# 64-wide attention: two score banks and two projection banks, the subtraction of the low parts one slot later, and softmax sums inverted and applied two units at a time

## The chip, the cores and the metric

The kernel runs on one core of a Trainium2 chip. The metric is the device time of one execution in microseconds (us). The five engines of the core each work through an instruction list of their own, in order: TensorE (PE; its weight loads are listed as PEld), VectorE (DVE), ScalarE (ACT), GpSimd (POOL) and SyncE (SP, which issues DMAs). They wait for each other with counting semaphores: `then_inc` adds one when an instruction is done, `wait_ge` holds an engine until a count is reached. PSUM, into which TensorE writes, has eight banks of 512 f32 columns on 128 partitions.

## The reference, cut to what matters

Four blocks follow one another with residual additions: a linear attention with decay, a feed-forward block with Walsh-Hadamard transforms, a softmax attention with heads of 16, and a last layer of which the first half is a causal attention with heads of 64 and the second a mixture of experts. The change touches the causal attention alone (x is 4 x 512 x 256, 32 query heads, 8 key heads):

```python
h = _rms(x, ln_w)
q = (h @ wq).reshape(B, S, NHEADS, HEAD_DIM)
k = (h @ wk).reshape(B, S, KVHEADS, HEAD_DIM)
v = (h @ wv).reshape(B, S, KVHEADS, HEAD_DIM)
q, k = _rope(q, k)
g = NHEADS // KVHEADS
k = jnp.repeat(k, g, axis=2)
v = jnp.repeat(v, g, axis=2)
scores = jnp.einsum('bqhd,bkhd->bhqk', q, k) / np.float32(np.sqrt(HEAD_DIM))
scores = jnp.where(causal[None, None], scores, jnp.float32(-1e+30))
attn = jax.nn.softmax(scores, -1)
o = jnp.einsum('bhqk,bkhd->bqhd', attn, v).reshape(B, S, NHEADS * HEAD_DIM)
x = x + o @ wo
```

## The kernel before

The causal attention runs in 32 rounds, one for each sequence (4) and key head (8). A round has four query heads and four row tiles of 128 queries, so 16 *units*, a unit being one head of one row tile. The row tiles go from the last to the first, so units 0 to 3 have 512 keys, 4 to 7 have 384, 8 to 11 have 256 and 12 to 15 have 128. A written table, `WIDE`, says what goes with each unit: its key is the slot 0 to 15, its entries are operations (kind, round offset, index), offset 1 being work for the next round and -1 what is left of the one before. Every engine walks the same list, `("scores", 0, slot)` and then the table's entries of the slot, and does its own part of each operation, in that order. `steady` is the list of a middle round; `first`, `last` and `drain` are the parts of it that exist at the ends. The loops of PE, DVE and ACT hold two rounds in a turn (`Fori` over pairs), that of POOL one.

The operations, by the line on which the profile shows them:

- scores: PE multiplies queries and keys, two instructions, into a score bank (L1776). DVE adds the mask and takes the negated row maximum, writing the scores to SBUF (the custom instruction L1033, after a small memset L1030). ACT takes the exponential with the row sums (L1406), held until the next slot or the next turn or values operation. DVE inverts the sum of the unit two before (`invert`, L1015), and POOL multiplies that unit's probabilities by it in place (`normalise`, L656). `behind` is that distance, 2.
- turn: PE transposes the probabilities of four heads for one key tile (L1786); DVE (even) or ACT (odd) copies them out (L1041, L1419). values: PE multiplies with v (L1798); after the last key tile ACT copies the result (L1432).
- project: PE multiplies with the output weights (L1807), DVE adds to the residual (L1046).
- qkv: PE projects one row tile of the next round (L1817); DVE does the rotary embedding in three products and copies v (`rope`, L1001 to L1008); POOL adds the two parts (L667).
- split: f32 is used as a sum of two fp32r parts. ACT casts the high part (L1440, one instruction for q and one for k), DVE subtracts it from the whole (L1052, again two instructions; both of its inputs lie in SBUF).
- turn_qk: PE transposes the parts of q and k (L1829), after the subtraction of that tile; ACT copies them into `wide_q` and `wide_k` (L1398).

The score banks are three: `SBANK = (0, 1, 2)`, taken in turn, so that PE may be two units ahead of the maximum (`units_in_use`). project and qkv share one bank, `YBANK = 7`: each waits until DVE has emptied it after the one before (semaphore `yb`). Transposes of q and k have bank 6, those of the probabilities 3 and 4, values 5.

Of the kernel before, what the change touches and what calls it, by code (L numbers as in the profile page):

```python
# [5 lines left out]
ALU = mybir.AluOpType  # L6
# [6 lines left out]
P = 128  # L13
D = 256
# [60 lines left out]
def two_layers(nc, x_in, slope, W_qkvu, W_out0, SU_ug, SU_dp, Wscale_ug, Wscale_dp, W_up, W_gate, W_down,  # L75
               Wq1, Wk1, Wv1, Wo1, ln_w, ff_ln_w, wq, wk, wv, wo, wg, w1, w3, w2, consts, out):
    ctx = ExitStack()
    with ctx:
# [209 lines left out]
        class Attention:  # L288
# [78 lines left out]
        def projected_at(slot, offset):  # L367
# [26 lines left out]
        def prologue(pieces):  # L394

            ops = [("stage", 0, 0)]
            for t in range(TB + 1):
                if t < TB:
                    ops.append(("qkv", 0, t))
                if t >= 1:  # L400
                    ops.append(("split", 0, t - 1))
                    ops += [("turn_qk", 0, pieces * (t - 1) + i) for i in range(pieces)]
            return ops
# [10 lines left out]
        SBANK, PTBANK, OBANK, MBANK, YBANK = (0, 1, 2), (3, 4), 5, 6, 7  # L414
# [207 lines left out]
        def _(pool):  # L622
# [26 lines left out]
            def pool_work(at, ops, it):  # L649


                def normalise(rnd, m):
                    pool.wait_ge(at.sem["inv"], rnd * at.units + m + 1)
                    n = P * at.keys(at.row_of(m))
                    p = at.prob(m)[:, 0:n]
                    nc.gpsimd.tensor_tensor(p, p, rinv[:, m:m + 1].to_broadcast([P, n]), ALU.mult).then_inc(at.sem["norm"], 1)  # L656

                for kind, d, a in ops:
                    n = it + d
                    if kind == "scores":  # L660
# [8 lines left out]
                if ops is at.windows["drain"]:  # L669
                    for m in range(at.units - at.behind, at.units):  # L670
                        normalise(it - 1, m)
# [106 lines left out]
        def _(v):  # L778
# [213 lines left out]
            def rope(at, n, t, v_dst):  # L992
# [3 lines left out]
                src = bank[YBANK][:, 0:320].rearrange("p (h d) -> p h d", d=hd)  # L996
# [8 lines left out]
                vp = bank[YBANK][:, 320:384]  # L1005
# [4 lines left out]
            def dve_work(at, ops, it, par, b, res):  # L1010


                def invert(rnd, m):
                    v.wait_ge(at.sem["exp"], rnd * at.units + m + 1)
                    nc.vector.reciprocal(rinv[:, m:m + 1], rowsum[:, m:m + 1]).then_inc(at.sem["inv"], 1)  # L1015

                if ops is at.windows["drain"]:
                    for m in range(at.units - at.behind, at.units):
                        invert(it - 1, m)
                for kind, d, a in ops:  # L1020
                    n = it + d
                    n0 = n * len(at.steps)
                    if kind == "scores":
# [11 lines left out]
                        if a >= at.behind:  # L1035
                            invert(n, a - at.behind)
                        elif reached(n):
                            invert(n - 1, at.units + a - at.behind)
# [3 lines left out]
                    elif kind == "project":  # L1042
# [3 lines left out]
                        nc.vector.tensor_tensor(rows, rows, bank[YBANK][:, None, 0:D], ALU.add).then_inc(at.sem["yb"], 1)  # L1046
# [204 lines left out]
        def _(act):  # L1251
# [148 lines left out]
            def act_work(at, ops, it, par, all_xT, b):  # L1400
# [9 lines left out]
                for kind, d, a in ops:  # L1410
# [26 lines left out]
                    elif kind == "split":  # L1437
# [117 lines left out]
        def _(pe):  # L1555
# [204 lines left out]
            def pe_work(at, ops, it, par, n_y, w_qkv, w_out):  # L1760

                for kind, d, a in ops:
# [3 lines left out]
                    if kind == "scores":  # L1766
# [6 lines left out]
                        if reached(n * at.units + a - at.units_in_use(a)):  # L1773
# [298 lines left out]
```

## Time and profile before

| | |
|---|---|
| time, median of 3 runs | 2133.78 us (2124.33 to 2141.91) |
| profiled execution | 2130.15 us, its span 2128.3 us |
| mean granted clock of TensorE | 0.941 |
| busy: PE, PEld, DVE, ACT, POOL | 85%, 57%, 59%, 52%, 42% of the span |
| the 32 rounds | from about 835 us to 1760 us of the span |

Busy time of PE is modelled: matmuls overlap, and each has a tail after its columns have streamed (four instructions of L1817 of 0.486 us each take 1.46 us together, so one starts every 0.325 us). So a PE that is busy is not a PE at its peak. A timeline row gives the start, how long the row's instructions took together, the engine, line, operation, result and operands, how many instructions it merges, and in brackets the idle time of the engine before it and what ended that.

### The profile page before, as it was taken

What the parts mean: (1) busy time and instruction counts of PE and PEld (TensorE: products, weight loads), DVE (VectorE), ACT (ScalarE), POOL (GpSimd) and SP (SyncE); (2) the same over time, 40 slices, a digit from 0 to 9 for tenths busy, and PEclk for the clock granted to TensorE, in tenths of its full rate; (3) what the DMA queues carried; (4) which work ended last, traced back from release to release, by engine and by line L of the source; (5) the groups of instructions that cost most, each with busy time, mean ns of one, the idle gap of its engine ahead of it and who ended that gap; (6) DMA issues with size and microseconds to landing.
All of it is one profiled execution on the core that took longest, in us unless ns stands there. A gap on an engine that the chain in (4) does not pass through costs nothing.

```text
span 2128.3 us, 36840 instructions
## 1 busy us (share of the span) xinstructions
PE 1799.8 (85%) x10666; PEld 1208.9 (57%) x10666; DVE 1248.9 (59%) x4282; ACT 1100.4 (52%) x2758; POOL 899.3 (42%) x1013
## 2 busy tenths in 40 slices
PE   4989899868787745999999999999999994799994
PEld 2656678733333323666666666666666663555552
DVE  5674454446686745666766666766666766622222
ACT  3324243235565423666666667666666672244442
POOL 3991000111221002545554445554445552588884
PEclk9989899958999987999999999999999996899997
DMA  5000020000001010000000000000000005455557
GB/s 150 1 1 1 1 60 1 0 0 1 1 1 40 0 43 1 1 1 1 1 1 1 1 1 0 0 1 1 1 1 1 1 0 199 140 83 84 82 83 165
DMA packets 61420, 61.34 MB, mean 29 GB/s; under 512 B 13136, under 2 KB 58320, under 8 KB 61264
## 3 DMA queue, kind: packets, MB, share of 16 engines
q0 software_dynamic: 15360, 20.98, 6.3%
q1 hardware_dynamic: 45904, 38.65, 5.6%
q8 instruction: 52, 0.85, 0.2%
q14 instruction: 104, 0.85, 0.1%
HBM read 40.48 MB, written 19.14 MB: 28 GB/s over the span
## 4 chain that ended last, share of the span: by engine, by line
PE 45%; issue 18%; DVE 17%; ACT 13%; POOL 3%; DMA 1%; DVEq 1%; SPq 0%; ACTq 0%; POOLq 0%
PE banks L1807 4%; PE banks L1995 3%; ACT wide_x L1440 3%; PE banks L1817 3%; PE banks L1871 3%; PE banks L1621 3%; PE banks L1846 2%; PE banks L1798 2%; PE banks L1776 2%; POOL wdT L724 2%; DVE wide_x L1052 2%; PE banks L1683 2%; ACT wugT L1454 2%; ACT wdT L1406 2%; PE banks L1913 2%
## 5 line engine op out<-in xcount | busy, mean ns | idle before, releaser
L1776 PE MATMUL banks<-wide_k,wide_q 128*128 128x512 f32 (+3 forms) x1024 | 320.1, 395 | 0.5 <-ACT wide_k L1398 0.5
L656 POOL TENSOR_TENSOR wugT<-wugT,con 128x512 f32<-128x512 f32 (+1 forms) x256 | 236.2, 934 | 119.2 <-DVE con L1015 119.2
L1406 ACT ACTIVATE wugT<-wugT,con 128x512 f32<-128x512 f32 (+1 forms) x256 | 170.5, 666 | 98.6 <-DVE con L1033 96.3
L1817 PE MATMUL banks<-late,xnT 128*128 (+1 forms) x512 | 196.5, 507 | 20.1 <-DVE xn L1046 16.4
L1776 PEld LDWEIGHTS banks<-wide_k,wide_q 128*128 128x128 f32 x1024 | 172.9, 191 | 52.5 <-issue 13.6
L1062 DVE TENSOR_REDUCE con<-banks 128x2 f32<-128x1024 f32 x128 | 154.6, 1213 | 67.6 <-PE banks L1859 66.6
L667 POOL TENSOR_TENSOR attn<-attn 128x320 f32<-128x320 f32 x128 | 111.2, 869 | 159.9 <-DVE attn L1003 159.3
L1052 DVE TENSOR_TENSOR wide_x<-attn,wide_x 128x256 fp32r<-128x256 f32 (+1 forms) x256 | 102.6, 441 | 119.4 <-ACT wide_x L1440 119.4
L1798 PE MATMUL banks<-attn 128*64 128x256 f32 x1280 | 169.5, 390 | 3.6 <-DVE attn L1041 3.6
L1033 DVE CUSTOM_DVE_ANT_0 wugT<-banks,wide_mask 128x512 f32<-128x512 f32 (+1 forms) x256 | 157.9, 617 | 6.9 <-issue 6.9
L1995 PE MATMUL banks<-w,late 128*128 x320 | 156.3, 611 | 2.4 <-issue 1.5
L1829 PE MATMUL banks<-ident_r,wide_x 128*128 128x128 f32 x768 | 112.7, 257 | 50.6 <-DVE wide_x L1052 45.8
L1237 DVE TENSOR_TENSOR late<-late,banks 128x256 f32<-128x256 f32 x80 | 33.7, 421 | 195.7 <-ACT late L1543 168.6
L1807 PE MATMUL banks<-late,attn 128*128 (+1 forms) x512 | 139.7, 395 | 8.4 <-DVE attn L1008 7.4
L738 POOL DMA_INDIRECT y_rows<-xnT,scatter_at x80 | 127.0, 1587 | 34.5 <-issue 22.3
L1786 PE MATMUL banks<-con,wugT 128*128 128x128 f32 x896 | 138.9, 278 | 0.5 <-POOL wugT L656 0.5
L1817 PEld LDWEIGHTS banks<-late,xnT 128*128 128x128 f32 x512 | 88.7, 193 | 81.3 <-issue 34.4
L1829 PEld LDWEIGHTS banks<-ident_r,wide_x 128*128 128x128 f32 x768 | 84.1, 141 | 73.1 <-ACT wide_k L1398 25.5
L656 POOL TENSOR_TENSOR attn<-attn,con 128x128 f32<-128x128 f32 x128 | 51.1, 399 | 170.3 <-DVE con L1015 170.3
L1419 ACT ACTIVATE attn<-banks 128x512 f32<-128x512 f32 x160 | 94.4, 590 | 41.0 <-PE banks L1786 41.0
L1798 PEld LDWEIGHTS banks<-attn 128*64 128x64 f32 x1280 | 79.2, 136 | 63.2 <-issue 24.9
L1454 ACT ACTIVATE wugT<-banks 128x1024 f32<-128x1024 f32 x86 | 88.0, 1023 | 48.7 <-PE banks L1846 48.2
(312 smaller groups left out, 4211.8 us busy)
## 6 DMA issues: line engine op xcount, KB each, us to landing
w<-in_L_ffn_w_dram SPq DMA_DIRECT2D x32, 256.0 KB, 6.1
late<-in_L_ffn_w_dram SPq DMA_DIRECT2D x16, 256.0 KB, 6.2
y_rows<-wqkv1T SPq DMA_DIRECT2D x1, 2176.0 KB, 7.9
x<-in_L_attn_x_dram SPq DMA_DIRECT2D x4, 512.0 KB, 9.1
late<-in_L_ffn_wq_dram SPq DMA_DIRECT2D x2, 1024.0 KB, 7.5
late<-in_L_ffn_wo_dram SPq DMA_DIRECT2D x1, 2048.0 KB, 8.1
h_rows<-wugT SPq DMA_DIRECT2D x1, 2048.0 KB, 7.0
y_rows<-x SPq DMA_DIRECT2D x1, 2048.0 KB, 13.2
```

Of the source, the lines that this page charges most:

```text
L656: nc.gpsimd.tensor_tensor(p, p, rinv[:, m:m + 1].to_broadcast([P, n]), ALU.mult).then_inc(at.sem["norm"], 1)
L1033: nc.vector.tensor_tensor_reduce(at.prob(a)[:, 0:kk], sc, wide_mask[:, S - kk:S], -1.0, 3.0e38, ALU.add, ALU.min, negmax[:, a:a + 1]).then ...
L1052: ins = nc.vector.tensor_tensor(dst(1), whole, high, ALU.subtract)
L1062: nc.vector.tensor_reduce(n_max[:, s % 4, j // 4, j % 4, :], banks[1 + pair % 2][:].rearrange("p (e n) -> p e n", e=2), AX, ALU.max, negat ...
L1406: nc.scalar.activation(at.prob(m)[:, 0:n], at.prob(m)[:, 0:n], ACT.Exp, bias=negmax[:, m:m + 1], scale=-1.0, accum_out=rowsum[:, m:m + 1]) ...
L1776: ins = nc.tensor.matmul(sbank[:, 0:keys], wide_q[:, side, i, qcols], wide_k[:, side, w, 0:keys], start=(w == 0), stop=(w == 1))
L1786: ins = nc.tensor.transpose(bank[PTBANK[a % 2]][:, P * i:P * i + P], at.prob(4 * q + i)[:, P * k:P * k + P], ident)
L1798: ins = nc.tensor.matmul(bank[OBANK][HD64 * e:HD64 * e + HD64, 0:D], wide_v[:, side, k, :], pT.rearrange("p (c e n) -> p e c n", e=2, n=P) ...
L1807: ins = nc.tensor.matmul(bank[YBANK][:, 0:D], at.onT[:, a % ring, P * c:P * c + P], w_out(n, c), start=(c == 0), stop=(c == chunks - 1))
L1817: ins = nc.tensor.matmul(bank[YBANK][:, 0:QKV], xnT[:, c, P * wide_tile(a):P * wide_tile(a) + P], w_qkv(n, c), start=(c == 0), stop=(c == ...
L1829: ins = nc.tensor.transpose(bank[MBANK][:, P * h:P * h + P].bitcast(F32R), src[:, t % 2, z + P * h:z + P * h + P], ident_r[:])
L1995: ins = nc.tensor.matmul(bank[j % 2], m_xT[:, j % 2, c, :], w13[:, bass.ds(e, 1), c, :, :].rearrange("p e i d -> p (e i d)"), start=(c == ...
```

## The change

Five edits to the 64-wide attention.

1. `SBANK` becomes `(0, 1)`: unit n uses bank n % 2, and PE waits for the maximum of the unit two before.
2. `YBANK` becomes `(7, 2)`: project and qkv alternate between the two, and in the steady rounds each waits for the last use but one (`n_y - spare`, `spare` = 1). In the other windows the waits are as before.
3. `split` is divided into `high` (ACT, in the old place) and `low` (DVE, as the first table entry of the next slot): from slots 4, 7, 10, 12 to slots 5, 8, 11, 13.
4. `invert` takes two units at a time, in odd slots, after the maximum of the slot.
5. `normalise` takes the same two units in one instruction, `[128, 2, n]`, and the turns wait for pairs.

```diff
+            def pair_of_probs(self, pair):
+                slot = 2 * pair % RING
+                src, first = (most_probs, 0) if slot < 8 else (more_probs, 8) if slot < 12 else (self.probs, 12)
+                return src[:, slot - first:slot - first + 2, :]
+
             def sbank(self, unit):
 
-                return SBANK[1 if unit == self.units - 1 else unit % 3]
-
-            def units_in_use(self, unit):
-
-                return 1 if unit in (1, self.units - 1) else 2
+                return SBANK[unit % 2]
+
+            def ybank(self, kind, a):
+
+                order = [(k, e) for k, _d, e in self.windows["steady"] if k in ("qkv", "project")]
+                return bank[YBANK[(order.index((kind, a)) + 1) % 2]]
...
-                4: [("project", -1, 2), ("split", 1, 0)],
-                5: [("values", -1, 9), ("qkv", 1, 1)],
+                4: [("project", -1, 2), ("high", 1, 0)],
+                5: [("low", 1, 0), ("values", -1, 9), ("qkv", 1, 1)],
                 6: [("turn_qk", 1, 0)],
-                7: [("project", -1, 3), ("turn_qk", 1, 1), ("turn", 0, 0), ("split", 1, 1)],
-                8: [("turn", 0, 1), ("qkv", 1, 2)],
+                7: [("project", -1, 3), ("turn_qk", 1, 1), ("turn", 0, 0), ("high", 1, 1)],
+                8: [("low", 1, 1), ("turn", 0, 1), ("qkv", 1, 2)],
                 9: [("turn_qk", 1, 2), ("turn", 0, 2)],
-                10: [("turn_qk", 1, 3), ("turn", 0, 3), ("split", 1, 2), ("qkv", 1, 3)],
-                11: [("turn", 0, 4)],
+                10: [("turn_qk", 1, 3), ("turn", 0, 3), ("high", 1, 2), ("qkv", 1, 3)],
+                11: [("low", 1, 2), ("turn", 0, 4)],
                 12: [("turn_qk", 1, 4), ("turn", 0, 5), ("values", 0, 0), ("values", 0, 1), ("values", 0, 2), ("values", 0, 3),
-                     ("split", 1, 3)],
-                13: [("turn_qk", 1, 5), ("turn", 0, 6)],
+                     ("high", 1, 3)],
+                13: [("low", 1, 3), ("turn_qk", 1, 5), ("turn", 0, 6)],
...
-        SBANK, PTBANK, OBANK, MBANK, YBANK = (0, 1, 2), (3, 4), 5, 6, 7
+        SBANK, PTBANK, OBANK, MBANK, YBANK = (0, 1), (3, 4), 5, 6, (7, 2)
...
-                def normalise(rnd, m):
-                    pool.wait_ge(at.sem["inv"], rnd * at.units + m + 1)
-                    n = P * at.keys(at.row_of(m))
-                    p = at.prob(m)[:, 0:n]
-                    nc.gpsimd.tensor_tensor(p, p, rinv[:, m:m + 1].to_broadcast([P, n]), ALU.mult).then_inc(at.sem["norm"], 1)
+                def normalise(rnd, pair):
+                    pool.wait_ge(at.sem["inv"], rnd * (at.units // 2) + pair + 1)
+                    n = P * at.keys(at.row_of(2 * pair))
+                    p = at.pair_of_probs(pair)[:, :, 0:n]
+                    nc.gpsimd.tensor_tensor(p, p, rinv[:, 2 * pair:2 * pair + 2].unsqueeze(2).to_broadcast([P, 2, n]),
+                                            ALU.mult).then_inc(at.sem["norm"], 1)
...
-                        if a >= at.behind:
-                            normalise(n, a - at.behind)
-                        elif reached(n):
-                            normalise(n - 1, at.units + a - at.behind)
+                        if a % 2 and a > at.behind:
+                            normalise(n, (a - at.behind) // 2)
+                        elif a % 2 and reached(n):
+                            normalise(n - 1, at.units // 2 - 1)
...
-                def invert(rnd, m):
-                    v.wait_ge(at.sem["exp"], rnd * at.units + m + 1)
-                    nc.vector.reciprocal(rinv[:, m:m + 1], rowsum[:, m:m + 1]).then_inc(at.sem["inv"], 1)
+                def invert(rnd, pair):
+                    v.wait_ge(at.sem["exp"], rnd * at.units + 2 * pair + 2)
+                    nc.vector.reciprocal(rinv[:, 2 * pair:2 * pair + 2], rowsum[:, 2 * pair:2 * pair + 2]).then_inc(at.sem["inv"], 1)
...
-                    elif kind == "split":
+                    elif kind == "low":
                         v.wait_ge(at.sem["hi"], n * TB + a + 1)
                         for dst, high, whole in parts(at, a):
                             ins = nc.vector.tensor_tensor(dst(1), whole, high, ALU.subtract)
...
-                        if reached(n * at.units + a - at.units_in_use(a)):
-                            pe.wait_ge(at.sem["max"], n * at.units + a - at.units_in_use(a))
+                        if reached(n * at.units + a - 1):
+                            pe.wait_ge(at.sem["max"], n * at.units + a - 1)
...
                         pe.wait_ge(at.sem["o_sb"], n * TB + a + 1)
-                        pe.wait_ge(at.sem["yb"], n_y)
+                        pe.wait_ge(at.sem["yb"], n_y - spare)
```

Left out of it: the same two forms in the drain window, the bank's name where it is read or written (`at.ybank(...)` for `bank[YBANK]`), ACT's `high` in place of `split`, and the waits of qkv (`n_y - spare`) and of the turns (`2 * q + 2` pairs).

## Rows read from the trace of the kernel before

**Rows 1.** Busy time by stretch, two rounds: stretch, us, busy us (instructions) by engine, clock

```profile
1212.22:1242.20 29.98, 27.16 (x171) 19.46 (x170) 19.97 (x97) 20.13 (x59) 14.64 (x20) 1.00 0.00 1
1242.20:1270.55 28.35, 26.85 (x171) 19.50 (x170) 19.87 (x97) 20.01 (x59) 14.64 (x20) 1.00 0.00 1
```

**Rows 2.** Who waited for whom: us in total, times, longest us

```profile
DVE wide_x L1052 <- ACT wide_x L1440: 119.4, 125, 2.7
...
PE banks L1829 <- DVE wide_x L1052: 45.8, 67, 2.4
...
PE banks L1817 <- DVE xn L1046: 16.4, 14, 1.3
...
PE banks L1807 <- DVE attn L1008: 7.4, 30, 0.3
```

**Rows 3.** Timeline, slot 2 of two successive rounds, TensorE and VectorE

```profile
1214.35 0.82 PE L1776 MATMUL banks<-wide_k,wide_q 128*128 128x512 f32 x2
1214.59 0.69 DVE L1033 CUSTOM_DVE_ANT_0 wugT<-banks,wide_mask 128x512 f32<-128x512 f32 x1
1217.78 1.55 PE L1817 MATMUL banks<-late,xnT 128*128 x4 [1.12 <-DVE xn L1046]
...
1246.20 1.55 PE L1817 MATMUL banks<-late,xnT 128*128 x4
```

**Rows 4.** Timeline, slots 4 to 7 of the first of these rounds

```profile
1221.23 2.04 POOL L656 TENSOR_TENSOR wugT<-wugT,con 128x512 f32<-128x512 f32 x2
1221.80 0.42 DVE L1046 TENSOR_TENSOR xn<-xn,banks 128x256 f32 x1
1222.47 1.28 DVE L1052 TENSOR_TENSOR wide_x<-attn,wide_x 128x256 fp32r<-128x256 f32 x2 [0.24 <-ACT wide_x L1440]
1224.25 0.46 PE L1829 MATMUL banks<-ident_r,wide_x 128*128 128x128 f32 x4
1225.38 1.13 PE L1807 MATMUL banks<-late,attn 128*128 x4 [0.25 <-DVE attn L1008]
```

**Rows 5.** Timeline, ahead of the rounds: the subtraction and an addition on GpSimd

```profile
815.54 1.28 DVE L1052 TENSOR_TENSOR wide_x<-attn,wide_x 128x256 fp32r<-128x256 f32 x2
815.57 1.10 POOL L667 TENSOR_TENSOR attn<-attn 128x320 f32<-128x320 f32 x1 [1.87 <-DVE attn L1003]
```

**Rows 6.** Timeline, slots 10 to 12 of the first round

```profile
1231.00 1.46 PE L1817 MATMUL banks<-late,xnT 128*128 x4
1232.98 0.62 DVE L1052 TENSOR_TENSOR wide_x<-attn,wide_x 128x256 fp32r<-128x256 f32 x2 [1.32 <-ACT wide_x L1440]
1233.53 0.48 DVE L1001 TENSOR_TENSOR attn<-banks,con 128x320 f32<-128x320 f32 x1
1233.74 0.53 PE L1829 MATMUL banks<-ident_r,wide_x 128*128 128x128 f32 x4 [0.43 <-DVE wide_x L1052]
1234.53 0.42 DVE L1033 CUSTOM_DVE_ANT_0 wdT<-banks,wide_mask 128x256 f32<-128x256 f32 x1
1234.55 0.87 POOL L667 TENSOR_TENSOR attn<-attn 128x320 f32<-128x320 f32 x1 [2.17 <-DVE attn L1003]
```

**Rows 7.** Timeline, slots 12 to 14 of the first round

```profile
1234.66 1.95 PE L1798 MATMUL banks<-attn 128*64 128x256 f32 x16
1237.10 0.62 ACT L1440 ACTIVATE wide_x<-attn 128x256 fp32r<-128x256 f32 x2
1238.51 0.53 PE L1829 MATMUL banks<-ident_r,wide_x 128*128 128x128 f32 x4 [0.72 <-DVE wide_x L1052]
```

**Rows 8.** Groups by form, GpSimd, 860 to 1728 us: count | busy us, mean ns

```profile
L656 POOL TENSOR_TENSOR wugT<-wugT,con 128x512 f32<-128x512 f32 x120 | 123.5, 1040 | 59.5 <-DVE con L1015 59.5
...
L656 POOL TENSOR_TENSOR wdT<-wdT,con 128x256 f32<-128x256 f32 x118 | 72.3, 613 | 64.6 <-DVE con L1015 64.4
```

**Rows 9.** Busy time by stretch, ahead of the rounds; PE is first, the clock third from last

```profile
819.80:823.20 3.40, 0.56 (x5) 0.40 (x4) 2.28 (x6) 0.43 (x1) 1.10 (x1) 1.00 0.00 0
823.20:826.60 3.40, 3.18 (x6) 1.43 (x6) 0.00 (x0) 1.05 (x4) 0.00 (x0) 0.51 0.00 0
```

More of the change, by code:

```diff
@@ L400, in prologue @@
                 if t >= 1:
-                    ops.append(("split", 0, t - 1))
+                    ops += [("high", 0, t - 1), ("low", 0, t - 1)]
                     ops += [("turn_qk", 0, pieces * (t - 1) + i) for i in range(pieces)]
@@ L669, in pool_work @@
                 if ops is at.windows["drain"]:
-                    for m in range(at.units - at.behind, at.units):
-                        normalise(it - 1, m)
+                    normalise(it - 1, at.units // 2 - 1)
             pool.wait_ge(f0["y"], 2 * B)
@@ L995, in rope @@
                 hd, h = at.hd, t % 2
-                src = bank[YBANK][:, 0:320].rearrange("p (h d) -> p h d", d=hd)
+                src = at.ybank("qkv", t)[:, 0:320].rearrange("p (h d) -> p h d", d=hd)
                 first_of = lambda name: mid(name)[0] + wide_tile(t) * hd
@@ L1004, in rope @@
                                         ALU.mult).then_inc(at.sem["rope"], 1)
-                vp = bank[YBANK][:, 320:384]
+                vp = at.ybank("qkv", t)[:, 320:384]
                 if reached(n - 1):
@@ L1010, in dve_work @@
             def dve_work(at, ops, it, par, b, res):
-                def invert(rnd, m):
-                    v.wait_ge(at.sem["exp"], rnd * at.units + m + 1)
-                    nc.vector.reciprocal(rinv[:, m:m + 1], rowsum[:, m:m + 1]).then_inc(at.sem["inv"], 1)
+                def invert(rnd, pair):
+                    v.wait_ge(at.sem["exp"], rnd * at.units + 2 * pair + 2)
+                    nc.vector.reciprocal(rinv[:, 2 * pair:2 * pair + 2], rowsum[:, 2 * pair:2 * pair + 2]).then_inc(at.sem["inv"], 1)
                 if ops is at.windows["drain"]:
-                    for m in range(at.units - at.behind, at.units):
-                        invert(it - 1, m)
+                    invert(it - 1, at.units // 2 - 1)
                 for kind, d, a in ops:
@@ L1034, in dve_work @@
                                                        negmax[:, a:a + 1]).then_inc(at.sem["max"], 1)
[L1035 to L1038, printed above, removed]
+                        if a % 2 and a > at.behind:
+                            invert(n, (a - at.behind) // 2)
+                        elif a % 2 and reached(n):
+                            invert(n - 1, at.units // 2 - 1)
                     elif kind == "turn" and a % 2 == 0:
@@ L1045, in dve_work @@
                         rows = res[:, bass.ds(b(n) * TB + r, 1), :]
-                        nc.vector.tensor_tensor(rows, rows, bank[YBANK][:, None, 0:D], ALU.add).then_inc(at.sem["yb"], 1)
+                        nc.vector.tensor_tensor(rows, rows, at.ybank("project", a)[:, None, 0:D], ALU.add).then_inc(at.sem["yb"], 1)
                     elif kind == "qkv":
                         rope(at, n, a, wide_v[:, (par + d) % 2, wide_tile(a), :])
-                    elif kind == "split":
+                    elif kind == "low":
                         v.wait_ge(at.sem["hi"], n * TB + a + 1)
@@ L1760, in pe_work @@
             def pe_work(at, ops, it, par, n_y, w_qkv, w_out):
+                spare = 1 if ops is at.windows["steady"] else 0
                 for kind, d, a in ops:
@@ L1780, in pe_work @@
                         q, k = at.steps[a]
-                        pe.wait_ge(at.sem["norm"], n * at.units + 4 * q + 4)
+                        pe.wait_ge(at.sem["norm"], n * (at.units // 2) + 2 * q + 2)
                         evac = at.sem[("pt_dve", "pt_act")[a % 2]]
@@ L1806, in pe_work @@
                         for c in range(chunks):
-                            ins = nc.tensor.matmul(bank[YBANK][:, 0:D], at.onT[:, a % ring, P * c:P * c + P], w_out(n, c),
+                            ins = nc.tensor.matmul(at.ybank("project", a)[:, 0:D], at.onT[:, a % ring, P * c:P * c + P], w_out(n, c),
                                                    start=(c == 0), stop=(c == chunks - 1))
@@ L1814, in pe_work @@
                         if reached(n_y):
-                            pe.wait_ge(at.sem["yb"], n_y)
+                            pe.wait_ge(at.sem["yb"], n_y - spare)
                         for c in range(DC):
-                            ins = nc.tensor.matmul(bank[YBANK][:, 0:QKV], xnT[:, c, P * wide_tile(a):P * wide_tile(a) + P], w_qkv(n, c),
+                            ins = nc.tensor.matmul(at.ybank("qkv", a)[:, 0:QKV], xnT[:, c, P * wide_tile(a):P * wide_tile(a) + P], w_qkv(n, c),
                                                    start=(c == 0), stop=(c == DC - 1))
```

2 lines of the change are left out of this document (1 added, 1 removed).

## The prediction

> **What bounds the kernel now.** I read the share of each engine first, then the stretch of the 32 rounds, then who waits for whom there, and last the timelines of two successive rounds, slot by slot. The stretches show that a turn of the loop is 58.3 us, 30.0 for one round and 28.35 for the other, with TensorE busy 54.0 of it and the other four engines a half to two thirds [rows 1]. No engine is full: each round is a chain of hand-overs, and PE idles about 2 us in it at its own waits. The list of waits names them: for the subtraction of the low parts (L1829 behind L1052, 45.8 us), for the projection bank after a residual addition (L1817 behind L1046, 16.4) and after a rotary embedding (L1807 behind L1008, 7.4) [rows 2]. Above these stands VectorE's own wait for ScalarE's cast, 119.4 us in 125 times. That last number is the one to distrust: VectorE is not the bound, and its idle time counts only where PE waits for what is queued behind it.
>
> So the change is worth what it does at four places of a round: slot 2, slots 5 to 7, slot 12 and slot 14. Elsewhere PE runs without a wait, and a place that gets later moves all that follows.
>
> **Slot 2: the second projection bank, the third score bank.** In the round with the loop jump VectorE begins its first maximum late, at 1214.59, and qkv starts at 1217.78 after waiting for the residual addition [rows 3]. With a second bank that wait is gone. But the scores of unit 2, which started at 1214.35, now need the maximum of unit 0, at 1214.59 + 0.69 = 1215.28; a hand-over to PE takes 0.14 (below, [rows 6]), with a weight load in front I take 0.28, so 1215.56. Then an estimated 0.55 for the scores (the row's 0.82 less its overlap and tail) and 0.9 for two values operations, of which four take 1.95 [rows 7]: qkv at 1217.0 instead of 1217.78, a gain of 0.77. In the other round qkv starts at 1246.20, right behind its values [rows 3], and gains 0.1 at most. Mean: **-0.4 us** a round; bounds -0.1 (the score bank eats it) and -0.9 (all of the loop round's 1.56 gone).
>
> **Slots 5 to 7: what the moved subtraction meets.** This is the step on which the forecast turns. The subtraction reads two tensors from SBUF. Free of GpSimd it takes 0.62 us for its two instructions [rows 6]. In slot 4 it takes 1.28: GpSimd is normalising from 1221.23 to 1223.27, and the subtraction, begun at 1222.47, is done at 1223.75, half a microsecond after GpSimd [rows 4]. Ahead of the rounds the order is the other: the subtraction begins at 815.54, GpSimd's addition 0.03 later; the addition takes 1.10 where it takes 0.87 alone [rows 6], and the pair of subtractions 1.28, ending at 816.82, 0.15 after GpSimd's 816.67 [rows 5]. Read together: one of the two engines has the way to itself for a whole instruction, and GpSimd gets in between the two subtractions. The maxima and copies, which read PSUM, show no such thing.
>
> The Trainium skill says the same ("SBUF — State Buffer", section "Who interferes with whom"): a VectorE instruction with two SBUF inputs and a GpSimd one that reads SBUF exclude each other for a whole instruction, and the first to issue wins. By that rule, with each subtraction asking separately, the sum below stands; by a lock that VectorE kept over both, it would be that of the second rival.
>
> In slots 5, 11 and 13 the table now puts the subtraction directly behind `invert`, and `invert` is what releases GpSimd's normalisation. And the normalisation is twice as long: from 1.040 us for 512 columns and 0.613 for 256 [rows 8], 0.19 + 1.67 ns a column, so a pair takes 1.90 (512 keys) or 1.04 (256). The collision, seen once a round before, is built in three times.
>
> Slot 5: pair 0 is normalised from 1221.23 to 1223.1. VectorE now does the maximum of unit 5 after the addition (1221.80 + 0.42 [rows 4]), inverts, and asks for the subtraction before 1223. Pair 1 is released in the same moment, so GpSimd goes on until 1225.0, and the second subtraction ends 0.28 later, at 1225.3. PE restarts 0.14 after a subtraction's end (1233.60 to 1233.74 [rows 6]), so turn_qk at 1225.45 instead of 1224.25. project then follows in 0.8 instead of 1.13, since its wait of 0.25 for the bank is gone: 1226.27 instead of 1225.38 [rows 4]. **+0.9**; bounds -0.35 (no collision: the wait for the bank alone) and +1.3.
>
> Slot 8 has no `invert` ahead of its subtraction; pair 2 (384 keys, 1.47 us) is done by then, with about 0.1 us to spare. Nothing.
>
> **Slot 12: the subtraction behind the rotary embedding.** Before, VectorE waits 1.32 us for the cast, subtracts from 1232.98 to 1233.60, and then does the rotary embedding of qkv 3, which PE had ended at 1232.46; PE's turn_qk starts at 1233.74, 1.28 after that end [rows 6]. After, VectorE's order is: rotary embedding (from 1232.51), maximum of unit 11 (1.00 later, 0.42 long [rows 6]), inversion, subtraction at 1233.94 at the earliest. Without any collision turn_qk is at 1233.94 + 0.62 + 0.14 = 1234.70, already **0.96 later**: the wait that VectorE saves is given back by PE. With it, GpSimd's addition for qkv 3 starts 1.02 after the rotary embedding (1234.55 against 1233.53) and takes 0.87 [rows 6], so it runs to 1234.4, pair 4 to 1235.44, the second subtraction to 1235.7: turn_qk at 1235.85. **+2.1**; bounds +0.96 and +2.3, and +1.3 if only the addition is waited for.
>
> **Slot 14.** PE's values end at 1234.66 + 1.95 = 1236.61, the copy and the cast follow on ScalarE (1237.10, 0.62 long), the subtraction and turn_qk at 1238.51, 1.90 behind the values [rows 7]. After, the copy no longer queues behind a late exponential: the cast can end about 0.2 earlier, at 1237.55. But in that time VectorE has done unit 13's maximum and inverted pair 5, so GpSimd starts 1.04 us at about 1237.5; then 0.28 and 0.21 for the two subtractions and 0.14: 1239.15. **+0.65**; bounds -0.2 and +0.8.
>
> **What costs or brings nothing.** Half the inversions (0.16 us each) and half of GpSimd's fixed 0.19: neither engine is the bound, GpSimd's being busy 14.6 of a round [rows 1]. The later end of a pair's first unit is covered, as turns 0, 4 and 7 come two slots after; turn 4 has about 0.1 us left, and past that every tenth costs 3 us in all. The two score banks delay PE only in slot 2 of the loop round; elsewhere the maximum of two units before is done half a microsecond or more ahead.
>
> **The clock.** Ahead of the rounds PE was busy 0.56 of 3.4 us, waiting for the rest, and the 3.4 us after that ran at a granted 0.51, that is 1.2 GHz [rows 9]; within the rounds, with a longest pause of 1.12, the clock is 1.00 [rows 1, 3]. After the change a round has one pause of about 2.5 us (slot 12) and two of 1.2 to 1.5. A fall costs at most half of its 3.4 us, 1.7, and nothing where PE would have waited anyway. I take one a round at half of that, **+0.85**; bounds 0 and two falls, +3.4.
>
> **Sum.** -0.4 + 0.9 + 2.1 + 0.65 + 0.85 = +4.1 us a round; 31 rounds prepare a next one, so +127 us. On the profiled execution that is 2130.15 + 127 = 2257; the median shown lies 3.6 above it, so 2261, I say 2260.
>
> **The rivals.** *The collision doesn't decide*: VectorE gets both subtractions in, or GpSimd is late enough. Then -0.4 - 0.35 + 0.96 - 0.2 = 0.0 a round, 2134; with the addition waited for in slot 12, +0.35, 2145. For it: three of a round's four subtractions ran free before. Against: the two orders in rows 4 and 5, and that `invert` now stands next to the subtraction. *Faster*: the subtraction is where the chain hangs, and moving it frees PE of its waits. It decides if the subtractions of slots 11 and 13 end before PE comes to turn_qk; then the three waits of rows 2, 45.8 + 16.4 + 7.4 = 70 us, go: 2064. Against: VectorE's list puts the rotary embedding of slot 10 ahead, which starts when PE hands it qkv 3, 1.28 us before PE wants the subtraction. *The clock*: without a fall the likeliest is 2235, with two a round 2313.
>
> **How the numbers follow.** Collision and slot 12 as above, with the clock between its bounds: 0.78, and 2180 to 2325 as its own range. No collision, 2134 to 2145: 0.13. Faster: 0.09. The low bound reaches into the second case, 2130; the high is two falls a round and a little. About 1% (21 us) is what a measurement can tell from no change: slower by more than that 0.78, within 0.13, faster 0.09.
>
> **What would show it.** Right: L1052 in slots 5, 11 and 13 at 1.2 to 2.5 us, ending just behind a row of L656; L1052's idle time behind L1440 mostly gone; PE's wait at L1829 two to three times as long; qkv of slot 2 without a wait; 1.9 us for L656 on 512 keys; granted clock under 1.00 in the rounds. Wrong: subtractions at 0.62 behind the inversion, or rounds of 58 us a turn or less. Then the step on the collision, or the order in slot 12, has failed.

## The result, and the profile after

The change makes the kernel slower: 2276.69 us median of 4 runs (2275.3 to 2284.73) against 2137.85 (2124.33 to 2143.62, 4 runs), a ratio of 1.0667 with a 95% interval of 1.0607 to 1.0726. The profiled execution took 2276.07 us, 146 more than that of before. The forecast was 2260, slower.

The page of after: its engines, the instruction queue, and two of its costliest groups:

```profile
PE 1853.6 (82%) x10666; PEld 1244.4 (55%) x10666; DVE 1339.1 (59%) x4026; ACT 1100.5 (48%) x2758; POOL 868.2 (38%) x757
...
q14 instruction: 33, 0.27, 0.0%
...
L1835 PE MATMUL banks<-ident_r,wide_x 128*128 128x128 f32 x768 | 117.5, 265 | 166.6 <-DVE wide_x L1057 163.7
...
L1057 DVE TENSOR_TENSOR wide_x<-attn,wide_x 128x256 fp32r<-128x256 f32 (+1 forms) x256 | 207.7, 850 | 10.9 <-ACT wide_x L1445 10.4
```

What answers to [rows 2]: VectorE's wait for the cast has shrunk from 119.4 us to 10.4, as the edit meant. In its place the subtraction itself (now L1057) is busy 207.7 us, and TensorE waits 163.7 us for it where it waited 45.8. VectorE has done 256 instructions fewer and is busy 90 us longer.

The three places, in a round that no fall of the clock disturbs (from 1210.58 us). Slot 5, timeline of VectorE, GpSimd and TensorE:

```profile
1219.12 0.16 DVE L1021 RECIPROCAL con<-con 128x2 f32<-128x2 f32 x1
1219.20 2.80 DVE L1057 TENSOR_TENSOR wide_x<-attn,wide_x 128x256 fp32r<-128x256 f32 x2
...
1217.93 3.93 POOL L662 TENSOR_TENSOR wugT<-wugT,con 128x1024 f32<-128x1024 f32 x2
...
1222.13 0.53 PE L1835 MATMUL banks<-ident_r,wide_x 128*128 128x128 f32 x4 [1.23 <-DVE wide_x L1057]
```

GpSimd normalises pairs 0 and 1 one after the other, 1217.93 to 1221.86; the two subtractions, asked for at 1219.20, end at 1222.00, 0.14 behind GpSimd. Slot 11:

```profile
1229.04 0.81 PE L1823 MATMUL banks<-late,xnT 128*128 x2
...
1229.88 0.49 DVE L1007 TENSOR_TENSOR attn<-banks,con 128x320 f32<-128x320 f32 x1 [0.89 <-PE banks L1823]
...
1231.31 1.78 DVE L1057 TENSOR_TENSOR wide_x<-attn,wide_x 128x256 fp32r<-128x256 f32 x2
...
1230.91 0.86 POOL L674 TENSOR_TENSOR attn<-attn 128x320 f32<-128x320 f32 x1 [1.06 <-DVE attn L1009]
1231.73 1.22 POOL L662 TENSOR_TENSOR wdT<-wdT,con 128x512 f32<-128x512 f32 x1
...
1233.23 0.53 PE L1835 MATMUL banks<-ident_r,wide_x 128*128 128x128 f32 x4 [2.42 <-DVE wide_x L1057]
```

qkv 3 ends at 1229.85, the rotary embedding starts 0.03 later, and the subtraction comes 1.43 after that, as worked out. It ends at 1233.09, 0.14 behind the pair's normalisation (1232.95), and PE, idle for 2.42 us, goes on at 1233.23: 3.38 after the end of qkv 3, where it was 1.28 [rows 6]. Slot 13:

```profile
1237.15 1.34 DVE L1057 TENSOR_TENSOR wide_x<-attn,wide_x 128x256 fp32r<-128x256 f32 x2 [0.26 <-ACT wide_x L1445]
...
1236.97 1.04 POOL L662 TENSOR_TENSOR wdT<-wdT,con 128x512 f32<-128x512 f32 x1 [4.02 <-DVE con L1021]
...
1238.62 0.53 PE L1835 MATMUL banks<-ident_r,wide_x 128*128 128x128 f32 x4 [1.34 <-DVE wide_x L1057]
```

Here GpSimd is first by 0.18 us and runs to 1238.01. The first subtraction ends 0.28 behind that, and the second follows it freely. Three rounds by stretch, answering to [rows 1]; clock third from last:

```profile
1210.58:1242.31 31.73, 26.74 (x171) 19.57 (x170) 22.78 (x89) 20.07 (x59) 13.67 (x12) 1.00 0.00 0
1277.18:1310.48 33.30, 28.31 (x172) 20.43 (x170) 22.79 (x89) 20.20 (x59) 13.67 (x12) 0.95 0.00 0
1242.31:1277.18 34.87, 29.90 (x171) 21.18 (x170) 22.78 (x89) 19.96 (x59) 13.67 (x12) 0.90 0.00 0
```

The same work takes 31.73, 33.30 or 34.87 us with no, one or two falls of the granted clock to 1.2 GHz, each lasting 3.4 us: 1.57 us of time for each fall. Rounds no longer alternate between 28.35 and 30.0 by the turn of the loop.

For comparing the kernels, the path of TensorE through a round, in us, worked out from the start and end of its operations in each trace. It is a mean over 28 middle rounds; column 1 has the rounds without and with the turn of VectorE's loop apart where they differ.

```
kernel               start of  qkv 0 to   project  end of    turn_qk  values   turn_qk  round  falls in
                     qkv 0     project    to end   qkv 3 to  slot 12  to       slot 14         28 rounds
                               of slot 7  of qkv 3 turn_qk   to end   turn_qk  to next
                                                   slot 12   values   slot 14  round
before               4.0, 5.6  7.63       7.07     1.29      2.87     1.89     3.65     29.20   0
after                3.89      8.45       6.93     3.38      4.26     2.52     4.26     33.70  35
e1_subtract_first    3.89      7.00       7.09     2.54      3.90     1.80     3.65     29.86  19
e2_subtract_back     3.89      7.42       7.33     1.23      2.87     1.89     3.64     28.28   0
e3_move_only         4.0, 5.7  7.90       7.53     2.96      3.80     2.13     3.65     32.81  19
e4_single_units      3.9, 4.9  7.74       7.43     2.96      3.43     2.10     3.65     31.69  10
e5_pairs_only        3.89      7.54       7.20     1.23      2.87     1.90     3.64     28.29   0
e6_banks_only        3.9, 4.95 7.56       7.08     1.29      2.87     1.90     3.65     28.76   0
e7_longer_list       3.9, 4.9  7.42       7.34     1.23      2.87     1.90     3.65     28.81   0
e8_busy_pauses       3.89      8.38       6.92     3.33      2.88     2.45     3.64     31.48   0
e9_subtract_placed   3.89      7.42       7.15     1.20      2.87     1.62     3.64     27.80   0
e10_write_only       3.89      7.00       6.95     2.54      3.98     1.80     3.64     29.81  20
```

### The profile page after: what moved, and what is told of

The parts are those of the page before. It is cut to its first block, busy times and chain, and to the rows that moved or that the text cites. A ratio compares the mean times of both kernels' runs of the same rounds, so it can differ in the third digit from the quotient of the medians.

```text
span 2273.9 us, 36088 instructions
## 1 busy us (share of the span) xinstructions
PE 1853.6 (82%) x10666; PEld 1244.4 (55%) x10666; DVE 1339.1 (59%) x4026; ACT 1100.5 (48%) x2758; POOL 868.2 (38%) x757
## 4 chain that ended last, share of the span: by engine, by line
PE 62%; DVE 17%; issue 10%; ACT 5%; POOL 4%; DMA 2%; SPq 0%; DVEq 0%; ACTq 0%; POOLq 0%
PE banks L1804 8%; DVE wide_x L1057 7%; PE banks L1823 6%; PE banks L1792 5%; PE banks L1813 5%; PE banks L1782 5%; PE banks L1835 4%; PE banks L1877 2%; PE banks L1626 2%; PE banks L2001 2%; PE banks L1852 2%; POOL wdT L730 2%; PE banks L1688 2%; ACT wugT L1459 2%; PE banks L1897 2%
## 5 line engine op out<-in xcount | busy, mean ns | idle before, releaser
L1835 PE MATMUL banks<-ident_r,wide_x 128*128 128x128 f32 x768 | 117.5, 265 | 166.6 <-DVE wide_x L1057 163.7
L662 POOL TENSOR_TENSOR wugT<-wugT,con 128x768 f32<-128x768 f32 (+1 forms) x128 | 219.3, 1724 | 12.8 <-DVE con L1021 12.8
L1057 DVE TENSOR_TENSOR wide_x<-attn,wide_x 128x256 fp32r<-128x256 f32 (+1 forms) x256 | 207.7, 850 | 10.9 <-ACT wide_x L1445 10.4
L1804 PE MATMUL banks<-attn 128*64 128x256 f32 x1280 | 210.4, 471 | 0.0
L1403 ACT ACTIVATE wide_q<-banks 128x512 fp32r<-128x512 f32 x128 | 76.5, 597 | 197.1 <-PE banks L1835 197.1
L1792 PE MATMUL banks<-con,wugT 128*128 128x128 f32 x896 | 146.0, 287 | 0.7 <-POOL wugT L662 0.7
L1804 PEld LDWEIGHTS banks<-attn 128*64 128x64 f32 x1280 | 99.1, 166 | 77.7 <-issue 59.0
L662 POOL TENSOR_TENSOR wdT<-wdT,con 128x512 f32<-128x512 f32 x64 | 72.4, 1131 | 169.6 <-DVE con L1021 169.5
L662 POOL TENSOR_TENSOR attn<-attn,con 128x256 f32<-128x256 f32 x64 | 39.2, 612 | 223.5 <-DVE con L1021 223.5
```

Source lines behind the costliest of these rows:

```text
L662: nc.gpsimd.tensor_tensor(p, p, rinv[:, 2 * pair:2 * pair + 2].unsqueeze(2).to_broadcast([P, 2, n]), ALU.mult).then_inc(at.sem["norm"], 1)
L1057: ins = nc.vector.tensor_tensor(dst(1), whole, high, ALU.subtract)
L1792: ins = nc.tensor.transpose(bank[PTBANK[a % 2]][:, P * i:P * i + P], at.prob(4 * q + i)[:, P * k:P * k + P], ident)
L1804: ins = nc.tensor.matmul(bank[OBANK][HD64 * e:HD64 * e + HD64, 0:D], wide_v[:, side, k, :], pT.rearrange("p (c e n) -> p e c n", e=2, n=P) ...
L1835: ins = nc.tensor.transpose(bank[MBANK][:, P * h:P * h + P].bitcast(F32R), src[:, t % 2, z + P * h:z + P * h + P], ident_r[:])
```

## The experiments

**e1_subtract_first.** The theory was that the inversion ahead of the subtraction lets GpSimd in; the rivals were the order alone, and the banks. So the two change places:

```diff
                         if a % 2 and a > at.behind:
-                            invert(n, (a - at.behind) // 2)
+                            pending = n, (a - at.behind) // 2
...
+                        if pending is not None and not (follow is not None and follow[0] == "low"):
+                            invert(*pending)
+                            pending = None
...
                     elif kind == "low":
                         v.wait_ge(at.sem["hi"], n * TB + a + 1)
                         for dst, high, whole in parts(at, a):
                             ins = nc.vector.tensor_tensor(dst(1), whole, high, ALU.subtract)
                         ins.then_inc(at.sem["qk"], 1)
+                        if pending is not None:
+                            invert(*pending)
+                            pending = None
```

> The kernel after, with one thing turned round on VectorE: in slots 5, 11 and 13 the subtraction (L1057 of after) comes ahead of the inversion, so that the pair's normalisation on GpSimd is released behind it and not ahead of it. Theory (the subtraction and the normalisation exclude each other): the second subtraction of slot 5 no longer waits for pair 1, that of slot 11 waits for GpSimd's addition alone, that of slot 13 is free at 0.62 us; turn_qk of slot 12 starts about 2.5 us after the end of qkv 3 in place of 3.4, that of slot 14 1.75 us after the values in place of 2.5, that of slot 6 1.5 us earlier; with most clock falls gone a round is 29 to 30.5 us and the time 2130 to 2175. Rival (only the order behind the rotary embedding counts, GpSimd plays no part): an inversion of 0.16 us has changed places, the time stays at 2265 to 2280. Rival (the banks are the cause): the same, 2265 to 2280.

Measured: 2161.29 us, ratio 1.0095 (1.0059 to 1.0131): moving an inversion of 0.16 us brings back 115 of the 139 us. The two instructions of the subtraction and what waited for them:

```profile
L1063 DVE TENSOR_TENSOR wide_x<-attn,wide_x x256: 277/419/946, 820.2 to 1761.5; 128x256 fp32r<-128x256 f32 x128
...
  PE banks L1844: 77.9, 66
```

The longest of the single instructions is 0.95 us where it was 1.98, TensorE's wait 77.9 where it was 163.7. In the table project of slot 7 and the turn_qk of slots 12 and 14 come 1.45, 0.84 and 0.72 earlier than in after. What is left against before is the order: slot 12 still waits 2.54, for the rotary embedding and GpSimd's addition, and there are still 19 falls of the clock in 28 rounds.

**e2_subtract_back.** The subtraction back behind the cast in slots 4, 7, 10, 12; the banks and pairs stay.

```diff
-                10: [("turn_qk", 1, 3), ("turn", 0, 3), ("high", 1, 2), ("qkv", 1, 3)],
-                11: [("low", 1, 2), ("turn", 0, 4)],
+                10: [("turn_qk", 1, 3), ("turn", 0, 3), ("high", 1, 2), ("low", 1, 2), ("qkv", 1, 3)],
+                11: [("turn", 0, 4)],
... (slots 4, 7 and 12 in the same way)
```

> The kernel after with the subtraction put back into its old slots 4, 7, 10 and 12, right behind the cast; banks and pairs stay as in after. Theory: what made it slow is gone, the banks and pairs alone bring 0.9 us a round in slot 2 and 0.3 in slot 7, so rounds of about 27.9 us and 2080 to 2115. Rival (banks are the cause: two score banks hold TensorE back): still above 2200. Rival (pairs are the cause, by the later end of a normalisation): still above 2200, with TensorE waiting at L1792 for GpSimd.

Measured: 2113.73 us, ratio 0.9885 (0.9863 to 0.9907), inside the range of the theory. The whole loss, and more, hangs on the place of the subtraction: the banks and the pairs together bring a gain. Slot 12 and slot 14 are where they were before (1.23 and 1.89).

**e3_move_only.** The kernel before with the third edit alone.

> The kernel before with one edit of the five: the subtraction one slot later. Three score banks, one projection bank, single inversions and normalisations. Theory: an inversion stands ahead of the subtraction in all four slots, each releasing a single normalisation (1.04, 0.83, 0.61, 0.61 us), and slot 12 has its order behind the rotary embedding: +1.7 us in slot 12, +0.25 in slot 14, about +0.2 in slots 6 and 9, +0.5 to 1 of clock: 2.6 to 3.1 us a round, 2215 to 2235. Rival (order alone): +1.0 us a round, 2160 to 2175. Rival (banks or pairs are the cause): as before, 2130 to 2145.

Measured: 2250.65 us, ratio 1.0520 (1.0492 to 1.0549): above the range of the theory by 16 us and far above the rivals' values. Slots 12 and 14 came as worked out, +1.67 and +0.24 us. Mis-sized were slots 5 to 9, +0.73 in place of 0.2: there the two subtractions take 1.86 us (slot 5) and 1.26 (slot 8, with an inversion ahead of it too), where they took 1.28 and 0.62 before. The clock took 0.93, within what was given. So the moved subtraction does harm alone, 113 us of it, without the pairs and the banks.

**e4_single_units.** After with inversions and normalisations one unit at a time.

> The kernel after with inversions and normalisations one unit at a time as before; the two banks each and the moved subtraction stay. Theory: what the subtraction waits for is a single normalisation: slot 6 gains 0.9 us, slot 12 0.4, slot 14 0.4, the clock some 0.5: 2215 to 2250. If the longer list of VectorE brings back the slow turn of its loop (1.6 us every second round, and more packets of the instruction queue, 104 before against 33 after), 25 us of that are lost again: 2240 to 2265. Rival (order alone): 2270 to 2280, or 2300 with the slow turn.

Measured: 2213.08 us, ratio 1.0367 (1.0324 to 1.0410). The slow turn of VectorE's loop is back: in every second round qkv 0 starts at 4.9 in place of 3.9. So the second range, 2240 to 2265, is the one that applies, and the time lies 27 us under it. The shorter normalisation lets the subtraction through sooner, about as worked out (slot 7 by 0.7, slot 12 by 0.42, slot 14 by 0.42). Mis-sized was the clock: with shorter pauses the falls drop from 35 to 10, which at 1.57 us is 1.4 a round where 0.5 was given, 28 us more over 31 rounds. Against that, the subtraction of slot 8 now has an inversion ahead of it and takes 1.26 us, and the end of qkv 3 comes 0.50 later after project (7.43 for 6.93). The slow turn pointed to the length of VectorE's list, which the next three runs take apart.

**e5_pairs_only** and **e6_banks_only.** The kernel before with edits 4 and 5, or with edits 1 and 2.

> The kernel before with one part alone: inversions and normalisations two units at a time. Theory: the pair's normalisation meets the subtraction only where it did before (slot 4, which PE does not wait for), so nothing is lost; and with eight fewer instructions a round in VectorE's list the slow turn of its loop is gone (after showed it gone, the kernel with single units showed it again): qkv of slot 2 at 4.0 us in every round where it was 4.0 and 5.6 by turns, 33 packets of the instruction queue for 104, about 2105 to 2122. Rival (the slow turn went with the second projection bank, or the pairs do nothing by themselves): 2130 to 2145. Rival (a longer normalisation is itself the cost): above 2150.

> The kernel before with one part alone: two score banks and two projection banks. Theory: in the rounds with the slow turn qkv of slot 2 comes at 4.9 us in place of 5.6, project of slot 7 about 0.25 us earlier, the rest as before: 0.6 us a round, 2110 to 2128. Rival (two score banks cost): 2140 or more, with TensorE waiting at L1783 for the maximum.

Measured: 2115.29 us, ratio 0.9883 (0.9857 to 0.9909), and 2124.88, ratio 0.9931 (0.9907 to 0.9955). With the pairs alone qkv 0 starts at 3.89 in every round; with the banks alone at 4.95 in the rounds with the slow turn, a gain of 0.65 where the prediction works out 0.77 for them. project of slot 7 gains little from its bank (7.56 against 7.63). The wait that the rival named does appear, in the rounds with the slow turn alone (880 to 1700 us: 11.1 us in 14 times), as the prediction worked out for slot 2; with the second projection bank the rounds still gain there. The two pairs of banks were never run apart.

```profile
PE banks L1783 <- DVE con L1039: 11.1, 14, 1.0
```

**e7_longer_list.** e2_subtract_back with eight more memsets of one column in a round of VectorE's list:

```diff
                         nc.vector.memset(negmax[:, 16 + a:17 + a], 0.0)
+                        if a % 2 == 0:
+                            nc.vector.memset(negmax[:, 32 + a:33 + a], 0.0)
```

> The kernel with the subtraction put back (banks and pairs kept) and eight more memsets of one column a round in VectorE's list, of 0.06 us each, which nobody waits for: as many instructions as the pairs had saved. If the length of the list makes the loop's turn slow: qkv of slot 2 at 4.9 us in every second round in place of 3.9, about 100 packets of the instruction queue, 2122 to 2135. If not: 2108 to 2120, as without the memsets.

Measured: 2127.84 us, ratio 0.9930 (0.9907 to 0.9952), for work that nobody waits for. That is 14 us above e2_subtract_back; the two were measured beside different runs of before, and it is 10 us by their ratios and 16 by their rounds (0.53 us, 31 times). qkv 0 starts at 4.9 in every second round. The page of e7_longer_list has 103 packets of the instruction queue, that of before 104, against 33 in after:

```profile
q14 instruction: 103, 0.84, 0.1%
```

So eight instructions that do nothing bring the slow turn back. The traces show 279 of VectorE's instructions from one branch of the loop to the next in before, e3_move_only, e4_single_units and e6_banks_only, and 278 here: these five have the slow turn, and 103 to 105 packets. The other seven kernels have 262, no slow turn, and 33 or 34 packets. Where between 262 and 278 it begins wasn't tried, and no run tells their number apart from where in memory they come to lie.

**e8_busy_pauses.** After, with transposes of the identity in TensorE's pauses:

```diff
+                        if reached(n * at.turns + a):
+                            pe.wait_ge(at.sem["m_sb"], n * at.turns + a)
+                        if ops is at.windows["steady"]:
+                            for e in range({0: 10, 4: 22, 6: 12}.get(a, 0)):
+                                nc.tensor.transpose(bank[MBANK][:, P * (e % 4):P * (e % 4) + P].bitcast(F32R), ident_r[:], ident_r[:])
                         if i == 0:
                             pe.wait_ge(at.sem["qk"], n * TB + t + 1)
-                        if reached(n * at.turns + a):
-                            pe.wait_ge(at.sem["m_sb"], n * at.turns + a)
```

> The kernel after with work put into TensorE's pauses: 10, 22 and 12 transposes of the identity ahead of its wait for the subtraction in slots 6, 12 and 14, into the bank that the wait is for; nothing reads them. Theory: the granted clock stays at 1.00 in the rounds, as the pauses are what it falls after; every round takes the 31.7 us that only the rounds without a fall take in after, 2205 to 2225. Rival (the rounds of 33.3 and 34.9 us have another cause, the collision's length say): 2265 to 2285, or longer by the added work.

Measured: 2207.66 us, ratio 1.0318 (1.0288 to 1.0348): 69 us less than after, for 44 useless transposes a round. By stretch, 900 to 1700 us:

```profile
900.00:1700.00 800.00, 775.77 (x5376) 596.68 (x5374) 581.28 (x2268) 509.25 (x1477) 350.09 (x306) 1.00 0.00 0
```

The clock is 1.00 throughout, no fall in 28 rounds, and a round takes 31.5 us, about what only the undisturbed rounds took in after. The subtractions take as long as in after (2.8, 0.63, 1.8 and 1.35 us for the four places). So about 69 us of the loss is the clock's.

**e10_write_only.** After with the normalisation replaced by a fill of the same size that reads nothing.

```diff
-                    nc.gpsimd.tensor_tensor(p, p, rinv[:, 2 * pair:2 * pair + 2].unsqueeze(2).to_broadcast([P, 2, n]),
-                                            ALU.mult).then_inc(at.sem["norm"], 1)
+                    two = rinv[:, 2 * pair:2 * pair + 2]
+                    nc.gpsimd.tensor_tensor(negmax[:, 32 + 2 * pair:34 + 2 * pair], two, two, ALU.mult)
+                    nc.gpsimd.memset(p, 1.0 / n).then_inc(at.sem["norm"], 1)
```

> The kernel after with the normalisation left out: GpSimd squares the pair's two inverses into two unused columns (it carries the wait) and then fills the pair's probabilities with a constant, a write of the same size that reads nothing; the attention's weights are then all alike. The subtraction stands behind the inversion as in after. Theory that GpSimd's reading and the subtraction's second SBUF input exclude each other, and writing alone does not: 0.6 to 0.9 us for the subtraction of slots 5 and 13, about 1.0 in slot 11 (the addition of qkv 3 still reads), 2130 to 2175. Rival (any GpSimd instruction shuts the subtraction out): it ends just behind the fill, in all three slots, and the time lies between 2180 and 2280 by the fill's length.

Measured: 2153.15 us, ratio 1.0063 (1.0039 to 1.0087). In slot 5 the subtraction takes 0.61 us, from 1317.72 to 1318.33, while a fill of 0.95 us begins at 1318.12; but there the subtraction began first. In slot 13 the fill is first by 0.05 us, as the normalisation was first in after:

```profile
1215.57 0.63 DVE L1058 TENSOR_TENSOR wide_x<-attn,wide_x 128x256 fp32r<-128x256 f32 x2 [0.26 <-ACT wide_x L1446]
...
1215.52 0.53 POOL L664 MEMSET wdT<- 128x512 f32 x1
```

The fill runs from 1215.52 to 1216.05, and the subtraction, begun at 1215.57, still takes 0.63 us where it took 1.34 behind the normalisation. The small multiplication, which reads, took 0.29 us beside the subtraction in slot 5 and 0.20 ahead of it in slot 13. In slot 11, where the addition of qkv 3 still reads, the subtraction takes 0.94. So it is GpSimd's reading that shuts the subtraction out; its writing doesn't. That is what the Trainium skill states ("SBUF — State Buffer", section "Who interferes with whom": one that only writes does not contend).

**e9_subtract_placed.** Banks and pairs, with the subtraction where the traces showed room: slots 4, 8, 10, and in slot 12 cast and subtraction ahead of the values.

```diff
... (slots 4 and 10 as in e2_subtract_back)
-                12: [("turn_qk", 1, 4), ("turn", 0, 5), ("values", 0, 0), ("values", 0, 1), ("values", 0, 2), ("values", 0, 3),
-                     ("high", 1, 3)],
+                12: [("turn_qk", 1, 4), ("turn", 0, 5), ("high", 1, 3), ("low", 1, 3), ("values", 0, 0), ("values", 0, 1), ("values", 0, 2), ("values", 0, 3)],
```

> Banks and pairs as in after, the subtraction placed by what the traces showed: slot 4 and slot 10 as before, slot 8 as in after (there it ran free in 0.63 us, in slot 7 it took 0.9), and cast and subtraction of slot 12 ahead of its four values operations, so that the cast no longer queues behind the copy that waits for them. Theory: 0.4 us a round in slot 9 and 0.6 in slot 14 on top of the kernel with the subtraction put back, 27.3 us a round, 2075 to 2095. Rival (the cast ahead of the copy delays project of slot 14 as much as it advances turn_qk, or the subtraction of slot 12 meets a normalisation): 2105 to 2120.

Measured: 2097.35 us, ratio 0.9807 (0.9781 to 0.9834): faster than both kernels, 16 us below e2_subtract_back, and 2 us above the range given. Both gains were over-sized: slot 14 came 0.27 us earlier in place of 0.6, and the stretch to qkv 3 0.18 in place of 0.4, as the subtraction of slot 8 still took 0.84 to 0.92. The trace shows what it meets there:

```profile
1104.02 0.84 DVE L1056 TENSOR_TENSOR wide_x<-attn,wide_x 128x256 fp32r<-128x256 f32 x2
...
1102.91 1.47 POOL L661 TENSOR_TENSOR wugT<-wugT,con 128x768 f32<-128x768 f32 x1
```

It is the normalisation of pair 2, which starts late because GpSimd does the addition of qkv 1 first (1102.08, 0.87 long), and runs to 1104.38. VectorE, no longer held up in slot 5, comes to the subtraction 0.36 us before that. In after it came 0.04 behind the end of that normalisation, which is why slot 8 looked free.

## Why the prediction was right, point by point

**Slot 2, -0.4: too small.** Measured 3.89 us in every round for 4.0 and 5.6, so -0.9 in the mean, the far bound. The working held for a kernel with the slow turn: 4.95 in e6_banks_only, a gain of 0.65 where it gave 0.77. What failed is the step that took the slow turn as given. Half the inversions, costed at nothing, end it: the pairs alone bring 27 us (e5_pairs_only). The prediction looked at what those instructions take, 0.16 us, and not at where they stand, in a loop.

**Slots 5 to 7, +0.9.** Measured +0.82. GpSimd goes from pair to pair and the second subtraction ends behind both, as worked out, at 0.14 in place of 0.28. The first one did get in between the two, in 0.89 us (the second took 1.98), and this changes the end by little. project followed turn_qk by 0.79 us, near the 0.8 that was used, though 1.13 less the wait of 0.25 is 0.88. Slot 8 cost nothing, as forecast, with 0.04 us to spare where 0.1 was given.

**Slot 12, +2.1.** Measured +2.09, of which e1_subtract_first and e10_write_only separate the parts: 1.25 for the order behind the rotary embedding with the addition in the way, 0.84 for the pair's normalisation. The 0.96 for the order without any collision was not run by itself.

**Slot 14, +0.65.** Measured +0.63; without the collision -0.09 (e1_subtract_first), where -0.2 was the bound.

**The clock, +0.85: too small.** There were 35 falls in 28 rounds, not one a round, and each cost 1.57 us, not half of 1.7: together 1.97 a round. Little of a fall is waited out, as TensorE has dense work just behind the pauses: the sixteen instructions of values take 3.60 us in a fall and 1.95 without one. What failed is the step that took one fall at half its price, the middle between nothing and the whole. Both the number and the price were too low, and 1.97 still lies well inside the bound of 3.4.

**The sum.** -0.9 + 0.8 - 0.1 + 2.1 + 0.6 + 2.0 = 4.5 us a round where 4.1 was forecast; times 31 that is 140 of the 146 us between the profiled executions. The other 6 lie ahead of the rounds: the first scores start at 840.47 us where they started at 834.75. That stretch differs between kernels that share it (828.80 in e2_subtract_back), and why was not followed. Two errors, one of -0.5 and one of +1.1, partly cancel, so that the sum came within 0.4 us a round is in part luck; the three collisions and the order in slot 12 were not luck.

**The rivals.** "The collision doesn't decide" is what e1_subtract_first and e10_write_only come near to, 2161 and 2153 where 2134 to 2145 was given; most of the difference is the clock, which that rival left out: 19 and 20 falls in 28 rounds, about 1.1 us a round. "Faster" would have needed VectorE to reach the subtraction ahead of TensorE, and slot 11's rows show it 1.43 us behind the rotary embedding's start. Two slips change no chance: a lock that VectorE kept over both subtractions would be the first rival's case (VectorE gets both in), not the second's; and "with two a round 2313" does not follow from the prediction's terms, which give 2340 for two falls at 1.7 us and 2287 at half of that.

**The signs.** They came as listed, with two sizes beyond what was given: the two subtractions of slot 5 take 2.80 us, not 1.2 to 2.5, and TensorE's wait at turn_qk is 3.6 times as long, 163.7 us for 45.8, in place of two to three.

## What to carry to other kernels

An engine's idle time is worth something only if what stands behind it is waited for: VectorE's 119 us of waiting went to 10, and TensorE waited 118 us more. Ahead of moving a VectorE instruction with two SBUF inputs, look at what the instruction in front of it releases on GpSimd; here a place of one instruction was worth 115 us. And when several parts are changed at once, run each alone: the pairs alone gained 27 us and the banks 18, and the moved subtraction, which alone cost 113, hid both.

## What the runs showed of the hardware beyond what was expected

- With 279 or 278 recorded instructions of VectorE from branch to branch, every second round brought TensorE's qkv 0 about 1.6 us later with one projection bank (before, e3_move_only) and 1.0 with two (e4_single_units, e6_banks_only, e7_longer_list); with 262 nothing of the kind shows. The instruction queue moved 103 to 105 packets in the first case and 33 or 34 in the other. Eight memsets of 0.06 us a round brought it back.
- The granted clock fell with short pauses of TensorE: with three, of 1.23, 2.42 and 1.34 us, in a round of 31.7, there were 35 falls to 1.2 GHz in 28 rounds; filling the pauses with unused transposes kept it at 1.00 and saved 69 us.
- When GpSimd's first normalisation of slot 5 in after ended, the waiting subtraction was let in although GpSimd's next one had been released: that one took 2.07 us in place of 1.89.

```profile
L662 POOL TENSOR_TENSOR wdT<-wdT,con 128x512 f32<-128x512 f32 x64 | 72.4, 1131 | 169.6 <-DVE con L1021 169.5
```

The page's mean for a pair with 256 keys shows it as well: 1.131 us, of 1.22 in slot 11, where the subtraction was let in ahead of it, and 1.04 in slot 13, where it came first.
